# Second layer's experts: first block of each expert read from a constant place, loads gated group by group

**Profile.** How to read it: one execution, slowest core, us unless ns; L and a number is a source line. 1 busy time by engine, 2 the same in 40 slices (tenths; PEclk the granted TensorE clock), 3 DMA queues, 4 the chain that set the end, 5 groups by cost and what they waited for, 6 DMA issues and landing times.

```text
span 1756.3 us, 43979 instructions
## 1 busy us (share of the span) xinstructions
PE 1543.9 (88%) x14968; PEld 1244.4 (71%) x14968; DVE 1334.7 (76%) x2901; ACT 1095.4 (62%) x3516; POOL 1093.3 (62%) x1111
## 2 busy tenths in 40 slices
PE   7999999999999999989968777998985179999966
PEld 6888888888888888866647663565654179998955
DVE  6889999989899989876624444788876258887876
ACT  5888888888888888843325544555551056666610
POOL 5676667676766676746735564657777736666642
PEclk9999999999999999989989987999995589999989
DMA  8400000000000000021245435112223955554456
GB/s 240 129 13 20 20 21 20 20 20 17 14 20 20 20 20 20 8 97 71 87 147 171 142 112 168 49 59 82 77 71 114 321 169 162 164 160 144 130 202 277
DMA packets 103082, 167.67 MB, mean 95 GB/s; under 512 B 20223, under 2 KB 75980, under 8 KB 102480
## 3 DMA queue, kind: packets, MB, share of 16 engines
q1 hardware_dynamic: 77136, 105.37, 19.6%
q0 software_dynamic: 22272, 56.15, 8.7%
q10 hardware_dynamic: 3456, 3.34, 0.6%
HBM read 95.31 MB, written 75.76 MB: 97 GB/s over the span
## 4 chain that ended last, share of the span: by engine, by line
PE 66%; issue 10%; DVE 8%; POOL 7%; DMA 2%; SPq 2%; another core or an unknown queue 2%; ACT 1%; ACTq 1%; DVEq 0%; POOLq 0%
PE layers_banks L321 14%; PE layers_banks L292 13%; PE layers_banks L307 9%; PE layers_banks L888 8%; PE layers_banks L899 5%; PE layers_banks L275 3%; PE layers_banks L281 3%; POOL l_rows_in L1180 3%; PE layers_banks L1270 3%; POOL l_by_token L1008 2%; PE layers_banks L876 2%; PE layers_banks L1283 1%; PE layers_banks L2159 1%; DMA l_rows_in<-layers_arena,l_routing_group_slots 1%
## 5 line engine op out<-in xcount | busy, mean ns | idle before, releaser
L466 POOL TENSOR_TENSOR w_down<-w_down,layers_arena 128x1024 f32<-128x1024 f32 x256 | 483.8, 1895 | 233.1 <-DVE layers_arena L420 232.1
L387 ACT ACTIVATE w_down<-layers_banks,layers_arena 128x256 f32<-128x256 f32 x1024 | 469.5, 499 | 2.4 <-DVE layers_arena L414 2.4
L1008 POOL DMA_INDIRECT l_by_token<-layers_arena x240 | 244.1, 1017 | 189.9 <-issue 112.8
L425 DVE COPY w_down<-layers_banks 128x1024 f32<-128x1024 f32 x256 | 312.3, 1220 | 40.9 <-PE layers_banks L307 36.6
L414 DVE TENSOR_REDUCE layers_arena<-layers_banks 128x4 f32<-128x1024 f32 x256 | 309.5, 1209 | 26.8 <-PE layers_banks L292 26.6
L292 PE MATMUL layers_banks<-layers_arena 64*128 64x256 f32 x2048 | 279.7, 385 | 1.8 <-ACT w_down L387 1.1
L321 PE MATMUL layers_banks<-w_down,layers_arena 128*64 128x256 f32 x2048 | 250.5, 386 | 1.6 <-DVE w_down L425 1.3
L387 ACT ACTIVATION_READ_ACCUMULATOR w_down<-layers_banks,layers_arena 128x1 f32 x1024 | 238.1, 233 | 0.0
L888 PE MATMUL layers_banks<-layers_arena 128*128 128x128 f32 x1600 | 206.4, 282 | 26.1 <-ACT layers_arena L931 20.5
L1180 POOL DMA_INDIRECT l_rows_in<-layers_arena,l_routing_group_slots x192 | 191.0, 995 | 57.6 <-issue 45.6
L307 PEld LDWEIGHTS layers_banks<-ident,w_down 64*128 64x128 f32 x4096 | 169.3, 138 | 77.2 <-issue 71.5
(11 more groups left out here) (227 smaller groups left out, 2567.2 us busy)
## 6 DMA issues: line engine op xcount, KB each, us to landing
layers_arena<-l_rows_in SPq DMA_DIRECT2D x240, 136.0 KB
weights<-l_by_token SPq DMA_DIRECT2D x32, 512.0 KB, 9.5
layers_arena<-in_ctx SPq DMA_DIRECT2D x64, 128.0 KB, 2.8
layers_arena<-l_by_token SPq DMA_DIRECT2D x32, 256.0 KB, 2.7
weights<-in_w_gu SPq DMA_DIRECT2D x16, 512.0 KB
l_rows_in<-zeros SPq DMA_DIRECT2D x1, 4352.0 KB
x_sb<-in_x SPq DMA_DIRECT2D x32, 128.0 KB, 2.5
w_down<-in_w_down SPq DMA_DIRECT2D x1, 4096.0 KB
```

The lines of the kernel that those rows point to most:

```text
L387: last = nc.scalar.activation(prob[:, n % 4, c, :], ps_s[:, n % 2, c, :], ACT.Exp, bias=negmax[:, n % 2, c:c + 1], accum_out=sums[:, n % 2 ...
L425: nc.vector.tensor_copy(prob_t[:, n // 2 % 2, n % 2, :, :, :].rearrange("p k c (d s) -> p d (k c) s", d=2), ps_t[:, :, :, :].rearrange("p ...
L466: nc.gpsimd.tensor_tensor(prob[:, n % 4, :, :], prob[:, n % 4, :, :], rsum[:, n % 2, :].unsqueeze(2).to_broadcast([P, 4, A_N]), ALU.mult). ...
L1008: pool.indirect_dma_start(m.by_token, bass.IndirectOffsetOnAxis(ap=place, axis=0), outs[:, r % OUTS, b, :], None, bounds_check=T * m.K - 1 ...
```

**Old kernel.**

- median of 3 runs: 1711.27 us
- lowest, highest: 1706.15, 1711.58 us
- span of the profiled execution: 1756.3 us
- TensorE busy: 1543.9 us, 88% of the span
- VectorE, ScalarE, GpSimd busy: 1334.7, 1095.4, 1093.3 us

**Reference program.**

```python
x = x + _L1_xattn_ref(_layernorm(x), ctx_2048, mask, ...)
h = _layernorm(x).reshape(-1, 256)
logits = h @ gate_w.T + gate_b                      # 32 experts
topk_logits, topk_idx = top_k(logits, 4)            # 4 experts of each token
topk_weight = softmax(topk_logits)
gate = ragged_dot(rows_by_expert, w_gate, group_sizes) + b_gate[gid]    # 256 -> 128
up = ragged_dot(rows_by_expert, w_up, group_sizes) + b_up[gid]
gate, up = minimum(gate, 7), clip(up, -7, 7)
outs = ragged_dot((up + 1) * gate * sigmoid(1.702 * gate), w_down, group_sizes) + b_down[gid]
x = x + sum of the 4 outs of each token, times topk_weight
```

**Patch.** The first block of every expert is taken out of the tables: blocks 0 to 31 are block 0 of experts 0 to 31, at the constant row `expert * CAP`, and make the first 16 pairs, with constant experts; the tables lay out the other 128 blocks. While routing, VectorE keeps for each expert in `need` how many groups of tokens must have landed before its first 128 rows are complete (8 where it never has that many before the last group), and GpSimd raises `landed` to 6, 7 and 8 as the groups land. SyncE loads the rows of the leading blocks in the order of the experts, each after a wait for `landed` to reach its `need`; pair 16 and later ones wait for all 8 groups. VectorE opens the stage instead of GpSimd. Of the 16 weight pieces 10 are loaded before the pads, at most 4 of them under way at a time, and the other 6 between the row loads of pairs 4 to 9; ScalarE waits for each piece at its pair. So that the experts' buffers can be used while scatters still read their source, that source moves to the end of the arena, and `w_now` to the memory of the attention's weights. The raising of ten semaphores by 8 at the start of the stage goes.

```diff
 
-    E, NB = m.E, m.NB
+    E, NB, lead = m.E, m.NB - m.lead, m.lead
     count, count_i, blocks, below, row = tb.count, tb.count_i, tb.blocks, tb.below, tb.row
     pe_done, dve_done, tables_ready = tb.pe_done, tb.dve_done, tb.tables_ready
 
     def sizes(dve):
         dve.wait_ge(pe_done, 1)
-        nc.vector.tensor_scalar(count[:, 0:1], ps[0][0:E, 0:1], float(P - 1), None, ALU.add).then_inc(dve_done, 1)
+        if lead:
+            nc.vector.tensor_scalar(count[:, 0:1], ps[0][0:E, 0:1], 1.0, 1.0, ALU.max, ALU.subtract).then_inc(dve_done, 1)
+        else:
+            nc.vector.tensor_scalar(count[:, 0:1], ps[0][0:E, 0:1], float(P - 1), None, ALU.add).then_inc(dve_done, 1)
...
 
-    LD = 8
     NP = NB // 2
+    LEADING = m.lead // 2
+    assert not m.lead or ph.used[0] <= ARENA - 2 * GT * RW
 
     def done(eng, s, it, r):
-        eng.wait_ge(s, it * BODY + (r + 1 + LD))
+        if r >= 0:
+            eng.wait_ge(s, it * BODY + (r + 1))
+
+    def enter(eng):
+        eng.wait_ge(opened, 1)
+        if LEADING:
+            eng.wait_ge(entered.landed, NG - 2)
+            eng.wait_ge(entered.later_written, entered.later_count)
+
+    def of_expert(e):
+        return slice(e, e + 1) if isinstance(e, int) else bass.ds(e, 1)
...
         def of_pair(it, r):
-
+            if r < LEADING:
+                return 2 * r, 2 * r + 1
...
         def load(r):
-            _, at = nc.values_load_multi_w_load_instructions(
-                m.block_row[0:1, 2 * r:2 * r + 2], (mybir.EngineType.SP,), min_val=0,
-                max_val=top, skip_runtime_bounds_check_because="block_tables makes rows of whole blocks")
+            if r < LEADING:
+                groups = [sp.value_load(m.need[0:1, 2 * r + b:2 * r + b + 1], min_val=1, max_val=NG) for b in range(2)]
+                at = [2 * r * m.CAP, (2 * r + 1) * m.CAP]
+            else:
+                _, at = nc.values_load_multi_w_load_instructions(
+                    m.block_row[0:1, 2 * r:2 * r + 2], (mybir.EngineType.SP,), min_val=0,
+                    max_val=top, skip_runtime_bounds_check_because="block_tables makes rows of whole blocks")
             if r == 0:
-                sp.wait_ge(opened, 1)
+                enter(sp)
+            if LEADING and r == LEADING:
+                sp.wait_ge(entered.landed, NG)
             if r >= BODY:
                 sp.wait_ge(tails_kept, r - BODY + 1)
             for b in range(2):
-                sp.dma_start(rows[:, r % BODY, b, :], m.rows_in[bass.ds(at[b], P), :]).then_inc(rows_loaded[r % BODY], 16)
+                if r < LEADING:
+                    sp.wait_ge(entered.landed, groups[b])
+                source = m.rows_in[at[b]:at[b] + P, :] if r < LEADING else m.rows_in[bass.ds(at[b], P), :]
+                sp.dma_start(rows[:, r % BODY, b, :], source).then_inc(rows_loaded[r % BODY], 16)
 
         for r in range(NP):
             load(r)
+            if 0 <= r - 4 < len(entered.pieces):
+                n, into, source = entered.pieces[r - 4]
+                sp.wait_ge(entered.weights_in[n % PIECES], 16 * (n // PIECES))
+                sp.dma_start(into, source).then_inc(entered.weights_in[n % PIECES], 16)
 
     @block.tensor
     def _(pe):
-        pe.wait_ge(opened, 1)
+        enter(pe)
...
                 e = experts_of(it, r + 2)
+                if r + 2 < LEADING:
+                    act.wait_ge(entered.weights_in[(r + 2) % PIECES], 16 * ((r + 2) // PIECES + 1))
                 for b in range(2):
                     last = nc.scalar.activation(w_now[:, r % 2, b, :, :].rearrange("p k n -> p (k n)"),
-                                                w_gu[:, bass.ds(e[b], 1), :, :].rearrange("p a k n -> p (a k n)"), ACT.Copy)
+                                                w_gu[:, of_expert(e[b]), :, :].rearrange("p a k n -> p (a k n)"), ACT.Copy)
...
     def _(dve):
-        dve.wait_ge(opened, 1)
+        if LEADING:
+            dve.sem_inc(opened, 1)
+        enter(dve)
...
     def _(pool):
-        for s in dict.fromkeys((x_made, x_ready, w_ready, gu_made, gate_ready, gu_used, function_ready, a_ready, y_made, y_ready)):
-            pool.sem_inc(s, LD)
-        entered(pool)
-        pool.sem_inc(opened, 1)
+        if not LEADING:
+            entered(pool)
+            pool.sem_inc(opened, 1)
...
         nc, m, K, E = self.nc, self.m, self.m.K, self.m.E
+        g = it * 2 + q
         done(dve, self.ranks_made, it, q)
+        if m.lead and g == 1:
+            nc.vector.tensor_scalar(self.need[:, :], self.ps[0:1, 0:E], float(P), 1.0, ALU.is_lt, ALU.add)\
+                .then_inc(self.need_steps, 1)
+        if m.lead and g > 1:
+            dve.wait_ge(self.need_steps, g - 1)
+            nc.vector.scalar_tensor_tensor(out=self.need[:, :], in0=self.ps[0:1, 0:E], scalar=float(P), in1=self.need[:, :],
+                                           op0=ALU.is_lt, op1=ALU.add).then_inc(self.need_steps, 1)
...
         nc.vector.tensor_copy(self.slots[:, (it * 2 + q) % self.RING, :], self.slots_f[:, :]).then_inc(self.slots_ready, 1)
+        if m.lead and g == NG - 1:
+            dve.wait_ge(self.need_steps, NG - 1)
+            nc.vector.tensor_copy(m.need[:, :], self.need[:, :]).then_inc(self.need_steps, 1)
...
         pool.sem_inc(self.rows_sent, 1)
+
+    def mark_landed(self, pool, groups, count):
+
+        n = 16 * GT * self.m.K
+        for g in groups:
+            pool.wait_ge(self.scattered[g % self.RING], n * (g // self.RING + 1))
+        pool.sem_inc(self.landed, count)
...
     HELD, BY_DVE = 8, 2 * GT
-    first = ph.used[0]
-    xf = ph.sbuf("xf", [P, XF, GT, RW])
-    parts = ph.arena[:, first:first + HELD * 2 * H].rearrange("p (d k n) -> p d k n", d=HELD, k=2)
+    at_end = ARENA - XF * GT * RW
+    xf = ph.arena[:, at_end:ARENA].rearrange("p (i j n) -> p i j n", i=XF, j=GT)
+    parts = ph.arena[:, at_end:at_end + HELD * 2 * H].rearrange("p (d k n) -> p d k n", d=HELD, k=2)
...
         tdone(sp, pv_made, NG // 2 - 1, BODY - 1)
-        for n, (into, source) in enumerate(later):
-            sp.wait_ge(rt.tails_set, len(in_order) + 1 + n * (len(rounds) - len(in_order) - 2) // len(later))
-            sp.dma_start(into, source).then_inc(later_written, 16)
+        for n, (into, source) in enumerate(later[:EARLY]):
+            sp.wait_ge(rt.tails_set, len(in_order) + 1 + (n + 1) // 3)
+            if n >= PIECES:
+                sp.wait_ge(weights_in[n % PIECES], 16 * (n // PIECES))
+            sp.dma_start(into, source).then_inc(weights_in[n % PIECES], 16)
...
                 rt.clear_tails(pool, xf)
-        for q in range(NG - Routing.RING, NG):
-            rt.mark_sent(pool, 0, q)
+            if r - FIRST == rounds.index((NG - 3, 3)) + 1:
+                rt.mark_landed(pool, (NG - 4, NG - 3), NG - 2)
+            if r - FIRST == rounds.index((NG - 2, 3)) + 1:
+                rt.mark_landed(pool, (NG - 2,), 1)
+        rt.mark_landed(pool, (NG - 1,), 1)
...
     block_tables(block, nc, sb, m, tb, [ps_x[:, 0, :], ps_x[:, 1, :], ps_s[:, 0, :], ps_s[:, 1, :]], counts_final)
-    return Entered(m, tb, later_written, written_before + 16 * len(later))
+    return Entered(m, tb, later_written, written_before, rt.landed, weights_in,
+                   [(n, into, source) for n, (into, source) in enumerate(later)][EARLY:])
...
         w1 = dict(gate=sbt("w1_gate", [P, KT, m1.E]), gate_b=sbt("w1_gate_b", [P, m1.E]),
-                  q=sbt("w1_q", [P, KT, H]), k=sbt("w1_k", [P, KT, H]), v=sbt("w1_v", [P, KT, H]), o=sbt("w1_o", [P, KT, H]),
                   bq=sbt("w1_bq", [P, KT]), bk=sbt("w1_bk", [P, KT]), bo=sbt("w1_bo", [P, H]),
                   beta=sbt("w1_beta", [P, H]), gamma=sbt("w1_gamma", [P, H]), rs=sbt("w1_rs", [P, 2]),
                   head_mask=sbt("head_mask", [P, C_HALF]), strip_mask=sbt("strip_mask", [P, C_HALF // 2]))
+        w1_qkvo = sbt("w1_qkvo", [P, 4 * KT * H])
+        qkvo = Views(w1_qkvo)
+        for n in ("q", "k", "v", "o"):
+            w1[n] = qkvo("w1_" + n, [P, KT, H])
+        w_ring1 = w1_qkvo[:, :].rearrange("p (i b k n) -> p i b k n", i=2, b=2, k=KT)
```

More of the change, by code:

```diff
@@ L24 @@
 LEAD = 2
+ARENA = 13950
+PIECES = 4
 class Views:
@@ L523, with __init__ @@
 class Moe:
-    def __init__(self, nc, name, experts, top, inner):
-        self.name, self.E, self.K, self.I = name, experts, top, inner
+    def __init__(self, nc, name, experts, top, inner, lead=0):
+        self.name, self.E, self.K, self.I, self.lead = name, experts, top, inner, lead
         self.CAP = T + P
@@ L533, in __init__ @@
         self.NB += -self.NB % 8
-        self.spare = self.NB - T * top // P
+        self.spare = self.NB - T * top // P + (1 if lead else 0)
         assert self.spare * P <= self.CAP
@@ L555, in tables @@
         self.pad_row = sbt("_pad_row", [1, E], I32)
+        self.need = self.block_row[0:1, 0:E] if self.lead else None
 def zero_operands(ph, block, nc, sb, w_down0, inner):
@@ L620, in __init__ @@
     def __init__(self, ph, m, bias):
```

(40 more changed lines are left out.)

**Effect.** Run time stayed within half a per cent, down by 0.25%.

Over 8 runs each, the kernel after takes 1706.36 us (1703.97 to 1709.90), the kernel before 1711.47 us (1706.15 to 1712.68). The ratio is 0.9975, with a 95% interval of 0.9965 to 0.9984: 0.25% faster, which is 4.3 us (the medians themselves differ by 5.1).

What follows compares the result with a forecast made beforehand. The way into the second layer's experts was taken as the bound, TensorE idle 35.55 us; 2 us from the start plus about 3 from a pair drawn ahead, less about 1, gave about 4 us: 1707.3 us, from 1692 to 1714.

Steps and rivals of the forecast that it cites:

- the one that kept the gain small: Second layer's experts: loads go in expert order, and the first expert needing the last group holds all behind until about 1409.
- 2 us for the start: Way into the second layer's experts: 2 us come from the start itself.
- 3 us for a pair drawn ahead: Second layer's experts: about 3 us from one pair drawn ahead, at about 3 us a pair of 24.
- 1 us lost: About 1 us goes to the new steps on VectorE and the waits on GpSimd.
- No pair gets cheaper, so only an earlier start counts: Second layer's experts: TensorE is full after its start, 81 matmuls in 10 us, about 3 us a pair.
- SyncE's pads keep the first load back: Before the second layer's experts: last scatters and SyncE's pads, 16.16 us from 1392.34, keep the first row load to 1410.81.
- 3 blocks' worth of rows is missing in the first 14 stores: Second layer's first 14 stores: 1.43 MB went out against 1.83 MB for full blocks, so small experts stand near the front.
- the way I named in which the kernel could be slower: GpSimd's last scatters delayed by waits and crowded DMA engines: each later round slips about 1 us, 1717 us; slower: chance 0.11.

**Why the prediction was right, and which of its parts were not.**

The prediction said 1707.3 us, a gain of about 4 us; measured were 1706.36 against 1711.47 us, by the ratio 4.3 us (0.25%). The sum was right. Of its parts, the one that kept the gain small was right. That the sum came out so closely is luck: of its terms, 2 us for the start, 3 us for a pair drawn ahead and 1 us lost, only the first has a counterpart in the runs, and a shorter wait of 2.6 us, which it did not name, stands in for the rest.

The main cause of the small result, as predicted: the change lets the second layer's experts start before all tokens are scattered, but takes them in the order 0, 1, 2, ..., and an expert with fewer than 128 rows before the last group has to wait for it. Expert 0 has 117 rows in all and expert 1 has 26. So the very first load waits for the last group: in the trace after it goes out at 1370.50 us, 0.13 us after the last scatter has landed, though the pads had been issued by 1352.26. With the early entry taken out altogether the kernel took 1705.85 and 1704.87 us on two chips, 0.9983 and 0.9969 of the kernel before, on either side of the 0.9975 with it. With the experts sorted by the group that they need, an order fixed for these inputs, it took 1692.70 and 1693.91 us, 11 to 13 us less than entering with all groups in the order of the experts on the same chips. The opportunity is real, and the order of the experts throws it away.

What the 4.3 us are instead: a shorter way in, and less traffic beside the last scatters. Before, GpSimd, after the last scatter had landed, raised ten semaphores one after the other and ran through its waits before it opened the stage: 1.58 us from the landing to the first load, now 0.13. Put back alone, this gave 1707.20 us, a ratio of 0.9988 to the kernel before, and 1.43 us from landing to load. And before, 16 weight pieces and the pads kept the DMA engines full from 1350 to 1360 us (a share of 1.06 in the trace) and at 0.74 in the ten after, so that GpSimd waited 4.14 us for a scatter round to land before it could reuse its buffer for the last one; now the shares are 0.68 and 0.27 and the wait is 1.55 us. With all 16 pieces ahead of the pads again the wait was 3.39 us and the kernel took 1707.45 us. With both put back the ratio was 0.9996 (0.9987 to 1.0005): the gain is gone, while everything else of the change is still in.

Step by step:

- No pair gets cheaper, so only an earlier start counts: right. 81 matmuls in 10 us before and after.
- SyncE's pads keep the first load back: true of the trace that it was read from, in which the pads landed last, at 1409.94, but not of a second trace of the same kernel, which lies at the timed runs: there they were issued by 1364.68, while the last group landed at 1371.60. The first trace is 45 us longer than the timed runs, but not in this stage: from the same scatter round to the first row load it has 55.4 us, the second 56.2. What differs here is the issue of the 16 pads, 16.16 us against 11.83.
- 3 blocks' worth of rows is missing in the first 14 stores, so small experts stand near the front: right in its conclusion, too large in size. By the routing these 14 blocks hold 1578 of 1792 rows, 1.7 blocks less than full.
- 2 us from the start itself: the prediction names no mechanism; its own lines leave 1.8 us between the first load at 1410.81, held by the pads, and a last landing at about 1409. The runs show another: the opening by GpSimd, 1.4 us.
- 3 us from one pair drawn ahead: wrong, 0. Not even the first pair could start early.
- 1 us lost to new steps and waits: not found. With and without them the kernel took 1704.87 and 1705.60 us on one chip, and 0.9983 and 0.9974 of the kernel before on two.
- What was missing: the shorter wait before the last scatter round, 2.6 us in the traces, and 0.3 us ahead of the round before it. It is the opposite of the way I named in which the kernel could be slower, that early weights and pads would crowd the last rounds. They were moved away from them.

The traces and the times agree: from the scatter round that follows the first weight load to the first row load the kernel before has 56.23 us and the kernel after 51.90, 4.3 us less, and these are the wait, the opening and the 0.3 us. How the gain splits between the two parts is known from the traces; by the times alone the intervals of the single reversals overlap with their neighbours, and only both together are clear: 0.9996 (0.9987 to 1.0005), against 0.9975 (0.9965 to 0.9984) for the kernel after and, on the same chip as both put back, 0.9974 (0.9963 to 0.9986) for the kernel after without early entry and the steps for it.

**What to carry to other kernels.**

Letting work start as soon as its own inputs are there gains nothing if a queue serves it in a fixed order and its head needs the last input: look at what the first item waits for, and sort by readiness. Here that was worth 11 to 13 us, where the whole change gave 4.3. Count the instructions between the last landing and the first use, and give them to an engine that is already done. And before a sum is built on one trace, hold its span against the timed runs and take a second trace: this one was 45 us long, and named another last event than the second.

**What was not expected of the hardware.**

Ten semaphore raisings in a row on GpSimd are not free: 0.02 us each by the trace with 0.06 us between them, and once 0.36, took 1.1 us, from 1371.65 to 1372.73, all of it between the last landing and the first load.

A scatter's landing depends on what else is in flight. The last one landed in 2.43 to 2.47 us, with little beside it, in the kernel before, the kernel after and the reversals. The last one of the round before took 5.04 us in the kernel before, whose pads were still being issued, 4.29 with 16 weight pieces ahead of the pads, and 2.46 in the kernel after. The pads of the sorted variant were issued by SyncE and ScalarE, beside scatters of GpSimd, and the last of ScalarE's took 6.12 us. The Trainium skill, in "DMA: Bandwidth & Descriptors", section "Issuing engines are not separate DMA queues", says that DMAs of ScalarE, SyncE and GpSimd run on the same 16 DMA engines and interleave. The traces agree: with SyncE's weights and pads moved to earlier or later, GpSimd's scatter landed 2.6 us sooner.
